# Adjacency tiles loaded in two halves each, with some ScalarE and VectorE work reordered, in a two-layer graph network kernel

## The chip, the cores and the metric

One Trainium2 chip, 8 cores. Each core runs the same program on one batch element; nothing is exchanged between cores. The time is device microseconds of the slowest core.

## The reference, cut to what matters

Batch 8, 1024 nodes, 128 features, all float32. Two layers, each followed by a residual sum and a layer norm.

```
# layer 0: attention; idx1, idx2 fold the node pairs so that row i of e has the logits of
# nodes 2i and 2i+1; softmax runs over axis 1
h   = x @ others_weight
e   = leaky_relu(u1[:, idx1] + u2[:, idx2], 0.1)
att = softmax(where(adj > 0, e, NEG_BIG), axis=1)
x   = layernorm(x + att @ h + x @ self_weight)
# layer 1: a gated graph network, 5 steps, with in_matrix = out_matrix = adj
for _ in range(5):
    m  = adj @ h                       # both halves of av
    z  = sigmoid([m, m] @ w3.T + b3 + u3);  r = sigmoid([m, m] @ w4.T + b4 + u3)
    hv = tanh([m, m] @ w5.T + b5 + (r * h) @ u5.T + c5)
    h  = (1 - z) * h + z * hv
x = layernorm(x + h)
```

## The kernel before, in words

The transposed adjacency matrix (1024 x 1024, 4 MB) lies in memory as eight tiles of 128 rows, 4 KB a row. SyncE loads the first head weights, `x`, the other head weights and then the eight tiles into `adj_in` (L266 to L270), all in one queue. Behind them, in the same queue, it issues for each tile a copy of its columns 0 to 511 from `adj_in` to `adjT` (`turn_low`, L273), when the tile has landed; the gate weights are loaded between the fourth and the fifth of these copies (L277). The columns of a tile from 512 on ("upper") are written to `adjT` by ScalarE (`round_high`, L438), which also gives the row sum `deg`.

The attention stage takes the tiles t = 0 to 7 one after the other, in a pipeline over four engines whose orders are written out by hand, with semaphores between them:

- GpSimd: `mark_absent(t)` (L308) turns columns 0 to 511 of the tile ("lower") into the large number `absent`. It is three tiles ahead (`AHEAD`, L27). Then, per tile, `scale_h` (L346, `hs`), `mark_absent(t + 3)`, `weigh_high` (L353, `g_hi`), `shared_weight` (L359, `weight`), in the loop of L364.
- VectorE (loop of L665): `logits(t)` (L619, with the minimum), `totals(t - 1)` (L640), `own_absent(t + 1)` (L604, needs `deg`), `invert(t - 1)` (L645, `rtotal`), `own_column`, `extras`, `weigh_low(t - 2)` (L657, `g_lo`).
- ScalarE (L451 to L468): `row_logits` (L426) of either half of the rows, needed by the logits of tiles 0 to 3 and 4 to 7; `round_high(t)`; `exponentials(t)` (L448, `prob` and its row sum); `copy_h` (L443), the copy of `h` of tiles 0 to 3 and 4 to 7 that `scale_h` reads.
- TensorE (L975): per tile eight products `lower_rows` (L949), one `without_neighbours` (L958) and two products `upper_rows` (L969) with the upper columns in `adjT`.

Then comes the layer norm, and the second layer, whose first product is that of L995 with `hN_hi`: five steps of products of the adjacency with the state, split in a high and a low part, and of the gates. Its order on TensorE stands in L1126 to L1212.

The parts of the order that the change touches:

```
row_logits(0); own_logits(0); round_high(0); copy_h(0); round_high(1); exponentials(0)
own_logits(1); round_high(2); exponentials(1); row_logits(1); round_high(3)
exponentials(2); copy_h(1); then round_high(t + 1), exponentials(t) for t = 3 to 7
```

## Time and profile before

| what | value |
|---|---|
| median of 3 runs | 118.92 us (118.85 to 128.56) |
| the profiled execution's own time | 118.52 us |
| its span, slowest core (core 4) | 116.7 us (cores: 115.3 to 116.7) |
| TensorE busy | 109.0 us, 93% |
| VectorE, ScalarE, GpSimd busy | 69.8, 65.9, 52.7 us |
| mean granted TensorE clock, core 4 | 0.983 |
| landing of an adjacency tile, median after its issue | 11.7 us |
| landing of a copy `adjT<-adj_in`, median | 8.2 us |

The span goes from a core's first to its last instruction; the run's own time is that of the slowest core with what lies around it. Engines work side by side, so their busy times don't add up. In the rows below, each timeline line is one instruction (or several of a kind, "x8"): its start, its duration, its engine, the line of the kernel, the operation, what it writes and reads. In brackets stands how long the engine sat idle just before, and what ended that.

### The profile page before, as it was taken

Reading aid. Unit: us, or ns where it says so; the run is one execution under the profiler, and the core shown is the slowest. Engines: PE = TensorE matmul, PEld = TensorE weight load, DVE = VectorE, ACT = ScalarE, POOL = GpSimd, SP = SyncE. Lnnn points to the kernel's source line nnn. Section 1 sums busy time; section 2 is a strip of 40 time slices with the busy share of each in tenths; the row PEclk is TensorE's granted clock in tenths of the full one; section 3 lists DMA queues with packets and bytes.
Section 4 is the critical chain, followed back from the end, with each engine's and each line's share of the span. In section 5 each row is a group of like instructions: output and inputs, shape, how many; then the busy total and the mean of one; then the engine's idle time right before and its main releaser. Section 6 shows DMA issues by size and latency. Waiting matters only on the chain.

```text
span 116.7 us, 1737 instructions; the slowest of 8 cores (115.3 to 116.7 us)
## 1 busy us (share of the span) xinstructions
PE 109.0 (93%) x546; PEld 87.5 (75%) x546; DVE 69.8 (60%) x225; ACT 65.9 (56%) x143; POOL 52.7 (45%) x85
## 2 busy tenths in 40 slices
PE   6999969999999999999999999999999999999900
PEld 6989738999686877787777877778878788785800
DVE  0202679988993379722897426776157962246980
ACT  4007699874865877424767227683247842454980
POOL 3004278979544640970316910439404099626000
PEclk9999999999999999999999999999999999999985
DMA  4489999991000000000000000000000000000005
GB/s 37 123 280 320 327 334 353 407 372 43 0 3 6 0 0 0 0 0 0 0 3 0 6 0 0 0 0 0 0 0 0 6 0 0 0 0 0 0 0 180
DMA packets 3608, 8.16 MB, mean 70 GB/s; under 512 B 528, under 2 KB 1168, under 8 KB 3600
## 3 DMA queue, kind: packets, MB, share of 16 engines
q1 hardware_dynamic: 3456, 8.00, 21.2%
q8 instruction: 4, 0.07, 0.2%
q10 hardware_dynamic: 144, 0.07, 0.2%
q14 instruction: 4, 0.03, 0.1%
HBM read 5.44 MB, written 0.52 MB: 51 GB/s over the span
## 4 chain that ended last, share of the span: by engine, by line
PE 77%; DMA 9%; ACT 5%; DVE 3%; SPq 2%; issue 1%; DVEq 0%
PE bank L995 32%; DMA adj_in<-adj_turned 9%; PE bank L1008 6%; PE bank L949 6%; PE bank L1005 6%; PE bank L1004 6%; PE bank L969 4%; PE bank L1065 4%; PE bank L1016 2%; PE bank L1014 2%; PE bank L1023 2%; PE bank L1053 2%; PE bank L1049 2%; PE bank L1048 2%; ACT adj_in L567 2%; PE bank L1058 1%
## 5 line engine op out<-in xcount | busy, mean ns | idle before, releaser
L995 PE MATMUL bank<-adjT,hN_hi 128*128 128x512 f32 x80 | 23.8, 396 | 0.0
L995 PE MATMUL bank<-adjT,hN_lo 128*128 128x512 f32 x80 | 23.1, 401 | 0.0
L391 POOL TENSOR_TENSOR adj_in<-adj_in,hT 128x512 f32<-128x512 f32 x6 | 7.8, 1293 | 27.0 <-ACT adj_in L521 27.0
L995 PEld LDWEIGHTS bank<-adjT,hN_hi 128*128 128x128 f32 x80 | 15.0, 188 | 3.2
L995 PEld LDWEIGHTS bank<-adjT,hN_lo 128*128 128x128 f32 x80 | 14.6, 188 | 3.4 <-DVE hN_lo L716 0.3
L758 DVE TENSOR_TENSOR m_lo<-bank,m_hi 128x512 fp32r<-128x512 f32 x10 | 6.9, 689 | 11.8 <-ACT m_hi L507 11.8
L507 ACT ACTIVATE m_hi<-bank 128x512 fp32r<-128x512 f32 x10 | 6.0, 599 | 13.1 <-PE bank L995 13.1
L1004 PE MATMUL bank<-m_hi,gate_hi 128*128 128x512 f32 x29 | 12.6, 434 | 0.0
L1008 PE MATMUL bank<-m_lo,gate_hi 128*128 128x512 f32 x29 | 11.6, 400 | 0.0
L1005 PE MATMUL bank<-m_hi,gate_lo 128*128 128x512 f32 x29 | 11.5, 395 | 0.0
L386 POOL TENSOR_TENSOR hT_lo<-hT,hT_hi 128x512 fp32r<-128x512 f32 x8 | 10.3, 1290 | 0.7
L535 ACT ACTIVATE hN_hi<-bank 128x256 fp32r<-128x256 f32 x16 | 5.7, 384 | 8.3 <-PE bank L1065 8.3
L949 PEld LDWEIGHTS bank<-hs,prob 128*128 128x128 f32 x64 | 8.1, 191 | 1.7 <-POOL hs L346 1.4
L529 ACT ACTIVATE bank<-bank,bias 128x256 f32<-128x256 f32 x20 | 8.1, 445 | 2.3 <-PE bank L1058 1.6
L781 DVE TENSOR_TENSOR bank<-adj_in,bank 128x256 f32<-128x256 f32 x16 | 6.8, 426 | 4.2 <-ACT bank L529 4.2
L949 PE MATMUL bank<-hs,prob 128*128 128x128 f32 x64 | 8.7, 279 | 0.6 <-POOL hs L346 0.6
L511 ACT ACTIVATE adj_in<-bank,bias 128x512 f32<-128x512 f32 x8 | 5.5, 689 | 6.3 <-PE bank L1008 6.3
L791 DVE TENSOR_TENSOR hN_lo<-bank,hN_hi 128x256 fp32r<-128x256 f32 x16 | 6.0, 418 | 3.7 <-ACT hN_hi L535 3.7
L898 PE MATMUL bank<-ones 128*128 128x128 f32 x30 | 6.3, 396 | 1.0 <-POOL ones L292 1.0
L785 DVE TENSOR_TENSOR hT<-adj_in,bank 128x256 f32<-128x256 f32 x16 | 6.7, 421 | 0.6
L516 ACT ACTIVATE adj_in<-bank,bias 128x512 f32<-128x512 f32 x10 | 6.8, 682 | 0.1
L1008 PEld LDWEIGHTS bank<-m_lo,gate_hi 128*128 128x128 f32 x29 | 5.4, 188 | 1.8 <-DVE m_lo L758 0.7
(142 smaller groups left out, 227.7 us busy)
## 6 DMA issues: line engine op xcount, KB each, us to landing
adj_in<-adj_turned SPq DMA_DIRECT2D x8, 512.0 KB, 11.7
adjT<-adj_in SPq DMA_DIRECT2D x8, 256.0 KB, 8.2
xT<-x_turned SPq DMA_DIRECT2D x1, 512.0 KB, 6.3
gate_in<-gate_w SPq DMA_DIRECT2D x1, 512.0 KB, 8.5
out<-adj_in SPq DMA_DIRECT2D x1, 256.0 KB, 2.2
head_in<-head SPq DMA_DIRECT2D x1, 128.0 KB, 7.2
out<-adj_in SPq DMA_DIRECT2D x1, 128.0 KB, 2.0
head_in<-head SPq DMA_DIRECT2D x1, 65.0 KB, 2.6
```

The source lines that it names most:

```text
L386: pool.tensor_tensor(hT_lo[u][:], src[:], hT_hi[u][:].bitcast(F32), ALU.subtract)\
L391: pool.tensor_tensor(rest[u], rest[u], before(n)[u][:], ALU.mult).then_inc(rest_ready[u], 1)
L516: act.activation(z[u], bG[u][:], ACT.Sigmoid, bias=bias[:, 0:1]).then_inc(z_ready[u], 1)
L529: act.activation(last_step(u, p) if n == STEPS - 1 else turned(u, p), bC[u][:, part(p)], ACT.Tanh, bias=bias[:, 2:3])\
L758: dve.tensor_tensor(m_lo[u][:], bM[u][:], m_hi[u][:].bitcast(F32), ALU.subtract)\
L781: dve.tensor_tensor(turned(u, p), z[u][:, part(p)], turned(u, p), ALU.mult)\
L785: dve.tensor_tensor(hT[u][:, part(p)], rest[u][:, part(p)], turned(u, p), ALU.add)\
L949: i = pe.matmul(y0(q), prob[:, t, q * P:(q + 1) * P], hs[:, t, :], start=False, stop=t == NT - 1, skip_group_check=True)
L995: i = pe.matmul(bM[o][:], part[k][:, q, :], adjT[:, k * HT + q, cols(o)], start=(first and part is parts[0] and q == 0), stop=(last and pa ...
L1004: pe.matmul(dst, gate_hi[:, gate, :], hi, start=first, stop=False, skip_group_check=onto)
L1005: pe.matmul(dst, gate_lo[:, gate, :], hi, start=False, stop=False, skip_group_check=onto)
L1008: return pe.matmul(dst, gate_hi[:, gate, :], lo, start=False, stop=last, skip_group_check=onto)
```

## The change

Each adjacency tile is loaded by two transfers of 256 KB, first the columns 512 to 1023, then the columns 0 to 511, each with its own semaphore. `round_high` waits for the first, `mark_absent` and the copies of SyncE for the second. On ScalarE `row_logits(1)` moves ahead of `round_high(2)`, and `copy_h(1)` ahead of `exponentials(2)`. On VectorE the inverses of tiles 0 and 1 stand right behind their totals; the others stay where they were.

```
--- before.py
+++ after.py
@@ -120,6 +120,7 @@
         head_loaded = sem("head_loaded")
         x_loaded = sem("x_loaded")
         adj_loaded = [sem(f"adj_loaded_{t}") for t in range(NT)]
+        upper_loaded = [sem(f"upper_loaded_{t}") for t in range(NT)]
         gates_loaded = sem("gates_loaded")
         const_ready = sem("const_ready")
         ws1_ready = sem("ws1_ready")
@@ -267,7 +268,8 @@
                 sp.dma_start(xT[:], x_turned).then_inc(x_loaded, 16)
                 sp.dma_start(head_in[:, FIRST:HEAD], head[:, FIRST:HEAD]).then_inc(head_loaded, 16)
                 for t in range(NT):
-                    sp.dma_start(adj_in[:, t, 0:N], adj_turned[t * P:(t + 1) * P, :]).then_inc(adj_loaded[t], 16)
+                    sp.dma_start(adj_in[:, t, H:N], adj_turned[t * P:(t + 1) * P, H:N]).then_inc(upper_loaded[t], 16)
+                    sp.dma_start(adj_in[:, t, 0:H], adj_turned[t * P:(t + 1) * P, 0:H]).then_inc(adj_loaded[t], 16)
                 def turn_low(t):
                     sp.wait_ge(adj_loaded[t], 16)
                     sp.dma_start(adjT[:, t, 0:H].bitcast(F32), adj_in[:, t, 0:H]).then_inc(low_copied[t // HT], 16)
@@ -434,7 +436,7 @@
 
                 def round_high(t):
 
-                    act.wait_ge(adj_loaded[t], 16)
+                    act.wait_ge(upper_loaded[t], 16)
                     act.activation(adjT[:, t, H:N + 1], adj_in[:, t, H:N + 1], ACT.Identity, accum_out=deg[:, t:t + 1])\
                        .then_inc(deg_ready, 1)
 
@@ -456,12 +458,12 @@
                 round_high(1)
                 exponentials(0)
                 own_logits(1)
+                row_logits(1)
                 round_high(2)
                 exponentials(1)
-                row_logits(1)
                 round_high(3)
+                copy_h(1)
                 exponentials(2)
-                copy_h(1)
                 for t in range(HT - 1, NT):
                     if t + 1 < NT:
                         round_high(t + 1)
@@ -668,11 +670,13 @@
                         logits(t)
                     if one:
                         totals(t - 1)
+                    if one and t <= 2:
+                        invert(t - 1)
                     if t + 1 < NT:
                         own_absent(t + 1)
                     if now and t % 2 == 1:
                         mark_empty(t // 2)
-                    if one:
+                    if 2 < t <= NT:
                         invert(t - 1)
                     if t + 1 < NT:
                         own_column(t + 1)
```

## Rows read from the trace of the kernel before

**Rows 1.** The list of cores: span in us, mean granted TensorE clock.

```profile
core 0: 116.0 us, clock 0.984
...
core 4: 116.7 us, clock 0.983
```

**Rows 2.** The chain of waits of core 4: start us, us, what.

```profile
3.06 11.01 DMA adj_in<-adj_turned
...
14.08 0.72 ACT adjT L438 x2
...
29.69 0.93 PE bank L995 x4
```

**Rows 3.** Busy time by stretch, core 4: us, engines busy (instructions), PEclk, DMA share, GB/s.

```profile
40.00:60.00 20.00, 20.00 (x91) 15.79 (x90) 13.30 (x28) 11.39 (x22) 7.64 (x7) 1.00 0.00 0
```

**Rows 4.** Timeline of GpSimd, core 4: start us, us, engine, line, operation, tiles.

```profile
14.13 0.62 POOL L308 TENSOR_SCALAR absent<-adj_in 128x512 f32<-128x512 f32 x1 [2.09 <-DMA adj_in<-adj_turned]
15.23 0.37 POOL L346 TENSOR_SCALAR hs<-h,rtotal 128x128 f32<-128x128 f32 x1 [0.48 <-DVE rtotal L645]
15.57 0.62 POOL L308 TENSOR_SCALAR absent<-adj_in 128x512 f32<-128x512 f32 x1
16.16 0.37 POOL L353 TENSOR_SCALAR g_hi<-hs,prob 128x128 fp32r<-128x128 f32 x1
16.52 0.27 POOL L359 TENSOR_SCALAR weight<-prob,rtotal 128x1 f32<-128x1 f32 x1
...
17.33 0.62 POOL L308 TENSOR_SCALAR absent<-adj_in 128x512 f32<-128x512 f32 x1
...
22.34 0.62 POOL L308 TENSOR_SCALAR absent<-adj_in 128x512 f32<-128x512 f32 x1
```

**Rows 5.** Timeline of VectorE, core 4.

```profile
13.35 0.27 DVE L640 TENSOR_SCALAR total<-prob,extra,psum_ 128x1 f32<-128x1 f32 x1
...
14.98 0.16 DVE L645 RECIPROCAL rtotal<-total 128x1 f32<-128x1 f32 x1
...
15.37 0.75 DVE L619 CUSTOM_DVE_ANT_0 nlogit<-bank,absent,nlogit 128x512 f32<-128x512 f32 x1
...
17.11 0.34 DVE L657 SCALAR_TENSOR_TENSOR g_lo<-bank,weight,g_hi 128x128 fp32r<-128x128 f32 x1
17.37 0.74 DVE L619 CUSTOM_DVE_ANT_0 nlogit<-bank,absent,nlogit 128x512 f32<-128x512 f32 x1
```

**Rows 6.** Timeline of ScalarE, core 4.

```profile
15.42 0.57 ACT L426 ACTIVATE bank<-bank 128x512 f32<-128x512 f32 x1
15.93 0.61 ACT L438 ACTIVATE adjT<-adj_in 128x513 fp32r<-128x513 f32 x1
...
17.25 0.57 ACT L443 ACTIVATE h<-bank 128x512 f32<-128x512 f32 x1
```

**Rows 7.** Issues of SyncE, core 4, in three stretches.

```profile
2.11 5.34 SPq L270 DMA_DIRECT2D adj_in<-adj_turned  x8
...
15.34 0.47 SPq L273 DMA_DIRECT2D adjT<-adj_in  x1
...
20.89 0.46 SPq L273 DMA_DIRECT2D adjT<-adj_in  x1
```

**Rows 8.** Timelines of core 0 (GpSimd, TensorE), then of core 4 (TensorE).

```profile
21.39 0.62 POOL L308 TENSOR_SCALAR absent<-adj_in 128x512 f32<-128x512 f32 x1 [0.33 <-DMA adj_in<-adj_turned]
...
28.59 1.10 PE L995 MATMUL bank<-adjT,hN_hi 128*128 128x512 f32 x4
...
29.53 1.09 PE L995 MATMUL bank<-adjT,hN_hi 128*128 128x512 f32 x4
```

**Rows 9.** DMA of core 4: 8 to 18, 21 to 22.2, and a stretch from 22.6.

```profile
DMA packets 887, 3.22 MB, mean 322 GB/s; under 512 B 97, under 2 KB 102, under 8 KB 887
...
DMA packets 245, 0.46 MB, mean 386 GB/s; under 512 B 29, under 2 KB 29, under 8 KB 245
...
22.60:23.60 1.00, 1.00 (x9) 0.96 (x9) 1.00 (x7) 0.85 (x3) 0.98 (x4) 1.00 1.09 421
```

More of the change, by code:

```diff
@@ L122, in build_program @@
         adj_loaded = [sem(f"adj_loaded_{t}") for t in range(NT)]
+        upper_loaded = [sem(f"upper_loaded_{t}") for t in range(NT)]
         gates_loaded = sem("gates_loaded")
@@ L269, in _ @@
                 for t in range(NT):
-                    sp.dma_start(adj_in[:, t, 0:N], adj_turned[t * P:(t + 1) * P, :]).then_inc(adj_loaded[t], 16)
+                    sp.dma_start(adj_in[:, t, H:N], adj_turned[t * P:(t + 1) * P, H:N]).then_inc(upper_loaded[t], 16)
+                    sp.dma_start(adj_in[:, t, 0:H], adj_turned[t * P:(t + 1) * P, 0:H]).then_inc(adj_loaded[t], 16)
                 def turn_low(t):
@@ L435, in round_high @@
                 def round_high(t):
-                    act.wait_ge(adj_loaded[t], 16)
+                    act.wait_ge(upper_loaded[t], 16)
                     act.activation(adjT[:, t, H:N + 1], adj_in[:, t, H:N + 1], ACT.Identity, accum_out=deg[:, t:t + 1])\
@@ L458, in _ @@
                 own_logits(1)
+                row_logits(1)
                 round_high(2)
                 exponentials(1)
-                row_logits(1)
                 round_high(3)
+                copy_h(1)
                 exponentials(2)
-                copy_h(1)
                 for t in range(HT - 1, NT):
@@ L670, in _ @@
                         totals(t - 1)
+                    if one and t <= 2:
+                        invert(t - 1)
                     if t + 1 < NT:
@@ L674, in _ @@
                         mark_empty(t // 2)
-                    if one:
+                    if 2 < t <= NT:
                         invert(t - 1)
```

## The prediction

> **What bounds the kernel now.** I read four views in this order. The list of cores gives 116.0 us to core 0 and 116.7 us to core 4 [rows 1]; the whole time is that of the slowest core (here core 4), so each step must be asked of more than one core. The chain of waits of core 4 then shows three parts [rows 2]: 11.01 us of the adjacency load, until 14.07; some ScalarE and VectorE work; and TensorE work from there, with the first product of the second layer (L995) in the chain at 29.69. Behind that point TensorE is full: in the stretch 40 to 60 it is busy for 20.00 of 20.00 us at clock 1.00 [rows 3]. So nothing the change does can shorten what comes after 29.7. It can only move its start. The span less the start of the first L995 is 116.7 - 29.53 = 87.2 us on core 4, and 116.0 - 28.59 = 87.4 us on core 0 [rows 1, 8]. I count on 87.3.
>
> What sets that start? GpSimd's order of work tells it best. In it every tile passes through `scale_h`, `mark_absent` (three tiles ahead), `weigh_high`, `shared_weight`. On core 4 one round of these four takes 0.34 + 0.59 + 0.36 + 0.26, about 1.55 us, where GpSimd waits for nobody: 15.23 to 15.57, 15.57 to 16.16, 16.16 to 16.52, and the 0.27 of the weight [rows 4]. I call it the beat. From the mark of tile 7 to the first L995 there are 29.53 - 22.34 = 7.19 us on core 4 and 28.59 - 21.39 = 7.20 us on core 0 [rows 4, 8]. That equality is the handle of the whole sum: **span = start of the last mark + 7.2 + 87.3**, on either core. The last mark has two possible bounds: GpSimd's beat, and the landing of tile 7. On core 4 tile 7 had landed at 20.89, where SyncE's copy waits for it [rows 7], 1.45 us before it was marked: core 4 is bound by the beat. On core 0 the mark stood idle 0.33 us for the load and began at 21.39 [rows 8]: core 0 is bound by the load.
>
> **The change part by part.**
>
> 1. *The inverses of tiles 0 and 1 behind their totals.* Core 4's first reciprocal starts at 14.98 [rows 5], because `own_absent(2)` stands before it and waits for the row sum of tile 2. Its input, the total of tile 0, was there at 13.35 + 0.27, so it will run at about 13.7. `scale_h(0)`, 0.25 behind it at 15.23, then waits for GpSimd alone: the mark of tile 2 starts at 14.13, when the low half is there, and the beat from mark to next operation is 0.59 (15.57 to 16.16) [rows 4]. So `scale_h(0)` starts at 14.73, 0.50 earlier. Cost: the reciprocal must now wait for its total on VectorE, about the total's own 0.27 us, twice. Queued behind it is `own_absent`, which each time waits for ScalarE's rounding anyway (that of tile 3 starts at 15.93 now [rows 6]); that wait hides it. At tile 0 it hides all of it; at tile 1 the rounding comes earlier (point 3), and `own_absent(3)` would run at 16.0 in place of 15.8. Nothing waits for that before 16.6 (point 4).
>
> 2. *GpSimd from there.* The mark of tile 3 could follow 0.34 after `scale_h(0)` (15.23 to 15.57), at 15.07, but it needs the low half of tile 3, landed at 15.34 [rows 7]. It starts at 15.40, only 0.17 earlier. Then +0.59 weigh 15.99, +0.36 weight 16.35, +0.26 `scale_h(1)` 16.61 (its inverse is there now), +0.34 mark of tile 4 at 16.95, against 17.33 [rows 4]: 0.38 earlier. Another round of the beat, 1.55, gives the mark of tile 5 at 18.5, of tile 6 at 20.05 and of tile 7 at **21.65**, 0.69 earlier than 22.34.
>
> 3. *ScalarE.* `row_logits(1)` (0.57) and `copy_h(1)` (0.57) cost the same as before [rows 6]; they move. The first now fills time in which ScalarE waited for tile 2, and so `round_high(3)` no longer has it ahead: with the upper half of tile 2 landed by about 13.3 (my estimate: half of the 1.63 us that 524 KB take at 322 GB/s [rows 9], before 14.08 [rows 2]), the rounding of tile 3 goes from 15.93 to about 14.8. `round_high(2)` itself would be pushed back only on a core where that upper half is there before 13.4; the bound is the 0.57 of the row logits. `copy_h(1)` now stands before `exponentials(2)`, whose result ends near 16.7 and is wanted by `totals(2)` at about 17.6. This cover is 0.9 us. If it were gone, at most 0.57 would show. No transfer is issued by ScalarE here.
>
> 4. *VectorE.* `logits(2)` can follow the mark of tile 2 at 14.8, against 15.37 [rows 5]. `weigh_low(0)`, now 17.11, will wait for the weight of tile 0 (16.35 + 0.27 = 16.62) and `logits(3)` follows 0.26 later, 16.9 against 17.37 [rows 5]. Thus GpSimd's gain is taken up by VectorE. If the upper half of tile 2 came hardly earlier than the low one, `logits(2)` would start at 15.3, but `weigh_low(0)` and all behind it would keep these times. What is late next is the low half, not the upper.
>
> 5. *SyncE and the load.* Eight more issues precede the first copy of a low half. The eight of now take 5.34 us, 0.67 each [rows 7]; sixteen end near 2.11 + 10.7 = 12.8 us, so the first copy, now issued when tile 0 has landed, goes out later. The queue hides it: it holds the adjacency tiles ahead of that copy until 20.9. A half tile is issued in 0.67 and moved in 0.8, so the queue doesn't run dry. The bytes are equal; rows of 4 KB become two of 2 KB. While the tiles load, core 4 moves 322 GB/s in packets nearly all of 4 KB. Later, in copies of 2 KB packets within the chip, its engines move 386, and in a mixture with the gate weights 421 [rows 9]. So 2 KB packets can be handled faster than the tiles come now, and the lower bound of the cost is 0. The upper one, if the engines' handling set the pace: 4.19 MB at 386 instead of 421 GB/s, 10.9 - 10.0 = 0.9 us on the last landing. I take 0.2, near the lower end, since 322 lies well below both.
>
> By the Trainium skill (DMA: Bandwidth & Descriptors, Where 436 GB/s comes from) a core gets about 358 GB/s from memory when its neighbour streams too; 322 here is under it, and by that rule the split costs nothing and the sum would be 0.2 better. The Trainium skill (DMA: Bandwidth & Descriptors, Why small descriptors are slow) also charges a fixed overhead for each packet; were the engines the limit, the sum would be that of the upper end, 119.1.
>
> **Sum.** Core 4: last mark 21.65, span 21.65 + 7.2 + 87.2 = 116.0. Core 0: last mark 21.39 + 0.2 = 21.6, span 116.0 + 0.2 = 116.2. The slowest core goes from 116.7 to 116.2: 0.5 us off. The profiled execution, 118.52 us, would be 118.0; it lies 0.4 under the median of the runs, 118.92, and so I predict **118.4**. Bounds of this case: load cost 0 gives 118.2, load cost 0.9 gives 118.92 - 116.7 + 116.9 = 119.1.
>
> **Rivals.**
>
> - *The load takes it all* (chance 0.22). On cores such as core 0 the last low half sets the span, and moving the upper half ahead helps nobody. With a cost of 0.5 to 0.9 on the last landing, core 0 ends at 116.5 to 116.9: 118.7 to 119.1. For it: core 0's idle time before its last mark. Against it: 322 against 386.
> - *Slower: waiting is paid per packet* (0.15). Under load a 4 KB packet takes 16 x 4096 / 322e3 = 204 ns, at 421 GB/s 156 ns: 48 ns of waiting. If each 2 KB packet paid that too, it would take 85 + 48 = 133 ns, a row 266, 31% over 204. The eight tiles, 13.0 us now, would take 17.0, the last mark of core 0 would slip by 4.0, and the span would be 120: 122.2 us. Half that effect gives 120.2. It turns the sign as soon as the last low half lands 0.7 us later than now. Against it: the stream is deep (all eight tiles are issued by 2.11 + 5.34 = 7.5 us [rows 7]), so waits overlap.
> - *Each transfer has an unhidden fixed cost* (0.03). Eight more at, say, 0.3 us (a fifth of the 1.63 us of a tile) would be 2.4 us: 120.6. Against it: the tiles follow each other at 322 GB/s without a gap. The Trainium skill (DMA: Bandwidth & Descriptors, Bandwidth) says to batch transfers to 1 MiB or more; here that rule speaks against halves of 256 KB, but not for queued ones as far as rows 9 tell.
> - *More than the sum* (0.05): smaller transfers make the slowest DMA engine lag less, so all low halves land 0.3 to 0.5 earlier, and both bounds move: 117.8 to 118.1.
>
> The forecast itself (gain 0.3 to 0.75) has 0.55. **Range:** its own is 118.15 to 118.7; with the first rival, the one of more gain and the lighter half of the slower one it is 117.9 to 119.6, which leaves out about 0.13. A measurement of this kernel tells about 2% (2.4 us) from no change. Over 2% faster (below 116.5) would need TensorE's own stretch to shrink: 0.01. Over 2% slower (above 121.3) needs three quarters of the per-packet effect: 0.04. Within: 0.95.
>
> **What would show it.** Right: the first `hs` 0.6 behind the start of the mark of tile 2, where it is 1.1 now; last mark between 21.3 and 21.8 on all cores, some with an idle time ended by the load; first L995 still 7.2 behind it; spans of the cores closer together, the slowest by 116.2. Wrong: last mark later than 22 with DMA as releaser (load slowed), GB/s in 8 to 18 under 300; or distance from last mark to L995 other than 7.2 (then another engine has become the bound); or 87.3 changed.

## The result, and the profile after

The changed kernel takes 119.29 us in the median of 22 runs (118.52 to 122.22), the kernel before 118.74 in 22 runs beside it (118.23 to 128.56). The ratio is 1.0051, interval 1.0032 to 1.0070: **slower by half a per cent**, where 0.5 us of gain was forecast. Runs in which the cores of one half of the chip had a lower granted clock and a longer span, or that took over 1.5% longer than the fastest of their kernel, are left out of the ratios and means. Beside the time I use the mean of the eight cores' spans, averaged over the runs (the core mean), since it varies less: 116.73 +- 0.04 us after, and 116.27 +- 0.02 for the kernel before, in 88 runs of it beside the experiments (of those beside the change the spans weren't kept). What follows "+-" is one standard error. The mean span of the slowest core is 117.5 after and 117.0 in those 88.

The list of cores of the changed kernel (span, granted TensorE clock), to be read against [rows 1]. The profiled execution took 118.83 us.

```profile
core 0: 117.0 us, clock 0.996
core 1: 115.7 us, clock 0.993
...
core 4: 116.8 us, clock 0.989
```

Core 0, which was to end at 116.2, ends at 117.0. Core 4, the one the forecast was built on, is as long as before (116.8 against 116.7). They fail in different ways.

**Core 0: the tiles are late.** Timeline of its GpSimd (start us, duration us, what; in brackets the idle time ahead), as in [rows 4, 8], and its first second-layer product:

```profile
13.87 0.62 POOL L310 TENSOR_SCALAR absent<-adj_in 128x512 f32<-128x512 f32 x1 [1.28 <-DMA adj_in<-adj_turned]
14.47 0.37 POOL L348 TENSOR_SCALAR hs<-h,rtotal 128x128 f32<-128x128 f32 x1
15.76 0.62 POOL L310 TENSOR_SCALAR absent<-adj_in 128x512 f32<-128x512 f32 x1 [0.92 <-DMA adj_in<-adj_turned]
...
17.65 0.62 POOL L310 TENSOR_SCALAR absent<-adj_in 128x512 f32<-128x512 f32 x1 [0.34 <-DMA adj_in<-adj_turned]
...
19.55 0.62 POOL L310 TENSOR_SCALAR absent<-adj_in 128x512 f32<-128x512 f32 x1 [0.35 <-DMA adj_in<-adj_turned]
...
22.70 0.62 POOL L310 TENSOR_SCALAR absent<-adj_in 128x512 f32<-128x512 f32 x1
```

```profile
29.89 0.86 PE L999 MATMUL bank<-adjT,hN_hi 128*128 128x512 f32 x3
```

The first `hs` is 0.60 behind the mark of tile 2, as forecast. Then the mark of tile 3 waits 0.92 us for its low half, the next two 0.34 and 0.35. The last mark is at 22.70, and from there the handle holds: 7.19 to L999, 87.1 more to the end.

**Core 4: the beat gained, and it was taken back behind it.** Its GpSimd, with TensorE's first product of the second layer below:

```profile
12.80 0.62 POOL L310 TENSOR_SCALAR absent<-adj_in 128x512 f32<-128x512 f32 x1 [1.24 <-DMA adj_in<-adj_turned]
...
21.31 0.62 POOL L310 TENSOR_SCALAR absent<-adj_in 128x512 f32<-128x512 f32 x1
...
26.53 1.00 POOL L316 TENSOR_TENSOR gate_sum<-gate_in 128x384 f32<-128x384 f32 x1 [0.66 <-DMA bias_in<-gate_b]
...
29.57 1.01 POOL L337 TENSOR_TENSOR gate_lo<-gate_sum,gate_hi 128x384 fp32r<-128x384 f32 x1
```

```profile
28.49 1.09 PE L999 MATMUL bank<-adjT,hN_hi 128*128 128x512 f32 x4
...
35.58 0.73 PE L999 MATMUL bank<-adjT,hN_lo 128*128 128x512 f32 x2 [0.18 <-DVE hN_lo L720]
```

The last mark is 1.03 earlier than in [rows 4], L999 1.04 earlier than in [rows 8] (21.31 + 7.18 = 28.49). But from there to the end it takes 88.3 us and not 87.2. GpSimd had to wait 0.66 us for the gate biases, which stand in SyncE's queue behind the tiles; so its `gate_lo` fell on VectorE's `hN_lo`:

```profile
29.62 1.24 DVE L720 TENSOR_TENSOR hN_lo<-x,hN_hi 128x256 fp32r<-128x256 f32 x1
```

The same operation takes 0.54 to 0.56 us on the seven other cores. Here it ends 0.28 us behind the end of `gate_lo` (30.86 against 30.58), and so it does on every core: 0.27 to 0.30 in all 32 that the profiles of before, after and the two with the orders alone show. So its end follows that of GpSimd's operation, and its length is what lies between. The last section has the cases that separate this from a mere coincidence of two regular orders. The layer norm is then 0.7 late and TensorE with it. Compared with core 1 of the same execution, whose L999 starts at 28.57, core 4 has lost 0.78 by the products of L1090 (109.55 against 108.85); the other 0.4 come behind these. Over all eight cores this is an exception: in the execution before no core waits for the biases, in the changed one this one does.

**All cores together.** The trace records when each transfer has landed. Mean over the eight cores, in us:

| | tile 2 | tile 3 | tile 4 | tile 5 | tile 6 | tile 7 | last mark | first L995/L999 |
|---|---|---|---|---|---|---|---|---|
| before | 13.07 | 14.47 | 16.10 | 17.61 | 19.37 | 20.91 | 21.54 | 28.74 |
| after, low halves | 13.41 | 15.01 | 16.58 | 18.02 | 20.11 | 21.52 | 21.87 | 29.08 |
| after, upper halves | 12.76 | 14.35 | 15.79 | 17.34 | 19.44 | 20.76 | | |

Each low half, the late part of each tile, lands 0.3 to 0.7 later than the whole tile did. The last mark is only 0.33 later. Before, it came 0.63 behind the landing of tile 7 in the mean, now 0.35, so part of the delay was taken from that slack (in split_only below, without the orders, it comes 0.28 behind, so this is not the orders' work). L999 is 0.34 later; core 4's 1.0 adds 0.12 to the mean. That is the 0.46 by which the mean span of this execution grew (116.05 to 116.51). The page of the profile (core 0, the slowest) shows what the load does; GB/s in 40 slices of 2.9 us, and the packets:

```profile
GB/s 31 133 325 206 327 309 345 406 387 120 0 3 6 0 0 0 0 0 0 0 3 0 6 0 0 0 0 0 0 0 0 6 0 0 0 0 0 0 0 179
DMA packets 4760, 8.16 MB, mean 70 GB/s; under 512 B 656, under 2 KB 1296, under 8 KB 4752
```

The fourth slice (8.8 to 11.7 us) moves 206 GB/s, where 322 was the pace of the tiles in [rows 9]. Later slices are as fast as ever. Over 8 to 18 us the eight cores now move 282 to 302 GB/s, where it was 306 to 330: the sign "under 300" that the prediction named for a load slowed down. So the question for the experiments: what in "two transfers per tile" costs 0.6 us on the last tile, and where is the gain of the orders.

### The profile page after: what moved, and what is told of

Its sections match the earlier page's. It is cut to its first block, busy times and chain, and to the rows that moved or that the text cites. A ratio compares the mean times of both kernels' runs of the same rounds, so it can differ in the third digit from the quotient of the medians.

```text
span 117.0 us, 1745 instructions; the slowest of 8 cores (115.7 to 117.0 us)
## 1 busy us (share of the span) xinstructions
PE 109.2 (93%) x546; PEld 87.6 (75%) x546; DVE 70.4 (60%) x225; ACT 65.9 (56%) x143; POOL 52.6 (45%) x85
## 4 chain that ended last, share of the span: by engine, by line
PE 74%; DMA 7%; issue 4%; POOL 4%; DVE 3%; ACT 2%; SPq 2%; POOLq 0%; DVEq 0%
PE bank L999 32%; DMA adj_in<-adj_turned 7%; PE bank L1012 6%; PE bank L1009 6%; PE bank L1008 6%; PE bank L953 4%; PE bank L1069 4%; PE bank L973 3%; PE bank L1020 2%; PE bank L1018 2%; PE bank L1027 2%; PE bank L1057 2%; PE bank L1053 2%; PE bank L1052 2%; ACT adj_in L569 2%
## 5 line engine op out<-in xcount | busy, mean ns | idle before, releaser
L999 PE MATMUL bank<-adjT,hN_hi 128*128 128x512 f32 x80 | 23.7, 396 | 0.0
L999 PE MATMUL bank<-adjT,hN_lo 128*128 128x512 f32 x80 | 23.1, 401 | 0.0
L999 PEld LDWEIGHTS bank<-adjT,hN_hi 128*128 128x128 f32 x80 | 15.0, 188 | 3.1
L999 PEld LDWEIGHTS bank<-adjT,hN_lo 128*128 128x128 f32 x80 | 14.6, 188 | 3.4 <-DVE hN_lo L720 0.3
L513 ACT ACTIVATE adj_in<-bank,bias 128x512 f32<-128x512 f32 x8 | 5.5, 689 | 6.3 <-PE bank L1012 6.3
L310 POOL TENSOR_SCALAR absent<-adj_in 128x512 f32<-128x512 f32 x8 | 5.0, 619 | 5.9 <-DMA adj_in<-adj_turned 5.9
L450 ACT ACTIVATE prob<-nlogit,nmax 128x513 f32<-128x513 f32 x8 | 5.8, 720 | 2.2 <-DVE nmax L621 2.1
```

The source lines that it names most:

```text
L999: i = pe.matmul(bM[o][:], part[k][:, q, :], adjT[:, k * HT + q, cols(o)], start=(first and part is parts[0] and q == 0), stop=(last and pa ...
```

## The experiments

Fifteen experiments with fourteen kernels (orders_only was run twice). "Orders" stands for the three moves of the change on ScalarE and VectorE. The first table has the times; "core mean" is the mean span as above, and "tile 7 lands" is the mean of the eight cores in one traced execution (the low half, where there are two). One trace is a weak witness for that: the same kernel gave 20.74 and 21.04, and the same loads 21.52 and 21.94. What a part costs is read from the core means. The core mean of the kernel before, on the same chips, was 116.23 to 116.29.

| kernel | loads of a tile | packets | orders | ratio [interval] | core mean | tile 7 lands |
|---|---|---|---|---|---|---|
| after | 2 column halves | 2 KB | yes | 1.0051 [1.0032, 1.0070] | 116.73 +- 0.04 | 21.52 |
| orders_only | 1 | 4 KB | yes | 0.9991 [0.9958, 1.0024] | 116.14 +- 0.05 | 20.74 |
| orders_again | 1 | 4 KB | yes | 0.9998 [0.9975, 1.0021] | 116.20 +- 0.03 | 21.04 |
| split_only | 2 column halves | 2 KB | no | 1.0043 [1.0007, 1.0080] | 116.74 +- 0.06 | 21.94 |
| one_2k | 1, packed source | 2 KB | yes | 1.0018 [0.9989, 1.0047] | 116.36 +- 0.06 | 21.18 |
| packed | 2, packed source | 2 KB | yes | 1.0003 [0.9959, 1.0047] | 116.38 +- 0.07 | 21.35 |
| one_1k | 1, packed source | 1 KB | yes | 1.0119 [1.0079, 1.0160] | 117.19 +- 0.10 | 22.60 |
| split_from_4 | 2 for tiles 4 to 7 | 4, 2 KB | yes | 1.0025 [0.9994, 1.0056] | 116.64 +- 0.05 | 21.44 |
| padded | 2, source rows 4352 B | 2 KB | yes | 1.0081 [1.0045, 1.0117] | 116.88 +- 0.05 | 21.97 |
| pitch_8k | 1, source rows 8 KB apart | 4 KB | yes | 1.0378 [1.0323, 1.0433] | 120.07 +- 0.05 | 25.13 |
| rows_64 | 2 of 64 rows | 4 KB | yes | 1.0470 [1.0415, 1.0524] | 120.99 +- 0.14 | 26.02 |
| low_first | 2, low half first | 2 KB | yes | 1.0081 [1.0047, 1.0115] | 117.08 +- 0.04 | 21.76 |
| upper_by_act | 2 queues | 2 KB | yes | 1.0458 [1.0391, 1.0525] | 120.02 +- 0.09 | 22.18 |
| light_before | less to load | | no | 0.9945 [0.9906, 0.9984] | 115.74 +- 0.04 | |
| light_orders | less to load | | yes | 0.9954 [0.9911, 0.9997] | 115.57 +- 0.06 | |
| light_invert | less to load | | inverses | 0.9930 [0.9890, 0.9970] | 115.62 +- 0.03 | |

### One part alone: the orders, the split

**orders_only** and **orders_again** (the same kernel, for a second profile and more runs):

```diff
                 own_logits(1)
+                row_logits(1)
                 round_high(2)
                 exponentials(1)
-                row_logits(1)
                 round_high(3)
+                copy_h(1)
                 exponentials(2)
-                copy_h(1)
...
+                    if one and t <= 2:
+                        invert(t - 1)
...
-                    if one:
+                    if 2 < t <= NT:
                         invert(t - 1)
```

> The adjacency tiles are loaded whole, as before; the orders of ScalarE and VectorE are those of the change. Theory 1 (the split loads slow the stream, the orders are good): the first scaled h starts 0.5 us earlier behind the mark of tile 2, the last mark of the cores that are bound by GpSimd's beat comes up to 0.7 us earlier (mean of the cores 21.54 to about 21.2), ratio to the kernel before 0.995 to 0.998, landings unchanged. Theory 2 (the moved row logits and copy of h, or the reciprocal that waits for its total, cost it): as slow as the change, ratio 1.003 to 1.007, and the last marks late with landings unchanged.

> The same kernel as in the run with the orders alone: whole tiles, the change's orders of ScalarE and VectorE. If the orders are a gain of 0.3 us in the mean of the cores' last marks, as the first look showed (21.23 against 21.54), they show it again, 21.1 to 21.3, with a ratio of 0.997 to 0.999. If that look was chance: last marks at 21.5, ratio 1.000.

**split_only:**

```diff
-  sp.dma_start(adj_in[:, t, 0:N], adj_turned[t * P:(t + 1) * P, :]).then_inc(adj_loaded[t], 16)
+  sp.dma_start(adj_in[:, t, H:N], adj_turned[t * P:(t + 1) * P, H:N]).then_inc(upper_loaded[t], 16)
+  sp.dma_start(adj_in[:, t, 0:H], adj_turned[t * P:(t + 1) * P, 0:H]).then_inc(adj_loaded[t], 16)
...
-                    act.wait_ge(adj_loaded[t], 16)
+                    act.wait_ge(upper_loaded[t], 16)
```

> Two transfers for each tile, upper columns first, with the orders of the kernel before. Theory 1: the low halves land later from tile 2 on (tile 7 by 0.6 to 0.8 us in the mean of the cores), last marks at 21.9 to 22.2, ratio 1.005 to 1.010, slower than the change itself since the orders' gain is missing. Theory 2: ratio 0.997 to 1.000.

Measured: the orders alone change nothing that shows in the time, and 0.09 +- 0.05 us in the core mean (116.17 over both against 116.26 beside them). The split alone costs 0.44 +- 0.07 in the core mean (116.74 against 116.29 beside it); with the orders 116.73, without 116.74. **The loss is the split's**, 0.56 measured against the orders alone, and the orders do little with or without it. The last marks, 21.23 in the mean of the first trace and 21.63 in the second against 21.54 before, say the same: by what was expected of orders_again, the 0.3 of the first was chance. And split_only, expected to be slower than the change, is as slow.

Why do they do little? GpSimd of core 1 of orders_only, where tile 2 landed late and the later ones early:

```profile
13.54 0.62 POOL L308 TENSOR_SCALAR absent<-adj_in 128x512 f32<-128x512 f32 x1 [1.45 <-DMA adj_in<-adj_turned]
14.13 0.37 POOL L346 TENSOR_SCALAR hs<-h,rtotal 128x128 f32<-128x128 f32 x1
14.81 0.62 POOL L308 TENSOR_SCALAR absent<-adj_in 128x512 f32<-128x512 f32 x1 [0.31 <-DMA adj_in<-adj_turned]
...
21.24 0.62 POOL L308 TENSOR_SCALAR absent<-adj_in 128x512 f32<-128x512 f32 x1
```

From the mark of tile 2 to the last one it takes 7.70 us; on core 4 of the kernel before it was 8.21 [rows 4]. The gain is real there, 0.5. But in the mean over the cores this way is 8.40 us before, and 8.40 and 8.47 in the two traces with the orders. On some cores of the same kernel a landing decides in its place; core 6 of orders_again:

```profile
20.79 0.37 POOL L346 TENSOR_SCALAR hs<-h,rtotal 128x128 f32<-128x128 f32 x1
22.16 0.62 POOL L308 TENSOR_SCALAR absent<-adj_in 128x512 f32<-128x512 f32 x1 [0.99 <-DMA adj_in<-adj_turned]
```

On others GpSimd has marked tile 2 before the first inverse is ready, and `hs` waits for that. It comes 0.6 to 0.7 behind the mark of tile 2 on nine of the sixteen cores of the two traces, and 0.9 to 1.4 on the other seven, with an idle time of 0.3 to 0.8 ended by the reciprocal.

The slowest core, which is the time, has 116.93 us in the mean over both, and 117.0 in the runs of before beside them.

### Less to load: what the orders are worth without the load in their way

The edit for **light_before**, **light_orders** (with the orders) and **light_invert** (with the inverses alone). Of tiles 3 to 7 the upper columns are not loaded; their rounding reads those of tile 2 in their place, so what these three kernels return is not the reference's result.

```diff
-  sp.dma_start(adj_in[:, t, 0:N], adj_turned[t * P:(t + 1) * P, :]).then_inc(adj_loaded[t], 16)
+  c = slice(0, N if t < 3 else H)
+  sp.dma_start(adj_in[:, t, c], adj_turned[t * P:(t + 1) * P, c]).then_inc(adj_loaded[t], 16)
...
-  act.activation(adjT[:, t, H:N + 1], adj_in[:, t, H:N + 1], ACT.Identity, accum_out=deg[:, t:t + 1])\
+  act.activation(adjT[:, t, H:N + 1], adj_in[:, min(t, 2), H:N + 1], ACT.Identity, accum_out=deg[:, t:t + 1])\
```

> The kernel before with a lighter load: of tiles 3 to 7 only the low halves are loaded, and their roundings read the upper half of tile 2 instead, so the numbers that come out are not the reference's; every engine has the same instructions. From tile 3 on no mark waits for its tile. Both theories: the last mark is bound by GpSimd's beat, 8.2 us behind the mark of tile 2 as on core 4 of the kernel before (22.34 against 14.13), on all cores; ratio to the kernel before 0.993 to 0.998.

> The same lighter load (tiles 3 to 7 without their upper halves) with the change's orders of ScalarE and VectorE. Theory A (the orders are worth 0.5 to 0.7 us, but in the real load the landings take them back): last mark 7.4 to 7.7 us behind the mark of tile 2, ratio to the light kernel before 0.994 to 0.996. Theory B (the orders gain nothing, because the scaled h comes no earlier): 8.1 to 8.2 us, ratio 1.000.

> The same lighter load with only the two inverses moved, ScalarE's order as before. If the inverses carry most of the gain: last mark within 0.2 us of the run with both orders. If ScalarE's moved row logits are needed too (the rounding of tile 3 is still late): a gain of at most 0.2 us over the light kernel before.

Measured: 0.55 us off the core mean by the lighter load alone, and 0.17 +- 0.07 more by the orders. With the inverses alone 0.12 +- 0.05, which can't be told from that. In the time itself the orders show no gain (0.9945 without, 0.9954 with them, where 0.994 to 0.996 between the two was expected). The traces (of executions that took 120.79 us for light_before, 119.83 for light_orders, 117.71 for light_invert) show the way from the mark of tile 2 to the last mark. It is 8.21 to 8.69 us in light_before, and the inverses alone leave it at 8.21 to 8.47. With all orders four cores need 7.71 to 7.82 and the other four 8.42 to 8.87, the mean 8.17 against 8.35. The 7.4 to 7.7 that were expected if the orders are worth 0.5 to 0.7 are touched at their upper edge by four cores. GpSimd of core 1 of light_orders shows the beat and where part of my 0.69 is:

```profile
13.57 0.62 POOL L309 TENSOR_SCALAR absent<-adj_in 128x512 f32<-128x512 f32 x1 [1.22 <-DMA adj_in<-adj_turned]
...
16.11 0.37 POOL L347 TENSOR_SCALAR hs<-h,rtotal 128x128 f32<-128x128 f32 x1 [0.34 <-DVE rtotal L646]
...
17.84 0.37 POOL L347 TENSOR_SCALAR hs<-h,rtotal 128x128 f32<-128x128 f32 x1 [0.19 <-DVE rtotal L646]
...
21.33 0.62 POOL L309 TENSOR_SCALAR absent<-adj_in 128x512 f32<-128x512 f32 x1
```

Where no tile is late, the second and the third `hs` wait for their inverses. The third is that of tile 2, which the change leaves in its old place: 0.19 of the 0.69 stays there. On the four cores that gain nothing the first `hs` itself waits, as on core 0 for 0.60 us:

```profile
12.05 0.62 POOL L309 TENSOR_SCALAR absent<-adj_in 128x512 f32<-128x512 f32 x1 [0.71 <-DMA adj_in<-adj_turned]
13.27 0.37 POOL L347 TENSOR_SCALAR hs<-h,rtotal 128x128 f32<-128x128 f32 x1 [0.60 <-DVE rtotal L646]
```

Its tile 2 is marked at 12.05, and VectorE is not done with the total of tile 0 until 12.97. **So the orders gain the 0.5 only where the total of tile 0 is done by the time tile 2 is marked**, as on core 4 of the kernel before (13.62 and 14.13).

### What about the split costs: count, packets or the source

In **packed** and **one_2k** the host lays the transposed adjacency out in two blocks, one of the lower and one of the upper columns. In packed each half tile is then one stretch of 256 KB. one_2k has eight transfers as before, of 2 KB packets. **one_1k** has four blocks and 1 KB packets. All three have the orders.

```diff
-    adj_turned = nc.dram_tensor("adj_turned", [N, N], F32, kind="ExternalInput").ap()
+    adj_turned = nc.dram_tensor("adj_turned", [2, N, H], F32, kind="ExternalInput").ap()
...
# packed
+  sp.dma_start(adj_in[:, t, H:N], adj_turned[1, t * P:(t + 1) * P, :]).then_inc(upper_loaded[t], 16)
+  sp.dma_start(adj_in[:, t, 0:H], adj_turned[0, t * P:(t + 1) * P, :]).then_inc(adj_loaded[t], 16)
# one_2k
+  sp.dma_start(adj_in[:, t, 0:N].rearrange("p (a c) -> p a c", a=2),
+               adj_turned[:, t * P:(t + 1) * P, :].rearrange("a p c -> p a c")).then_inc(adj_loaded[t], 16)
# one_1k: the same with [4, N, N // 4] and a=4
```

> The change, but the upper and the lower columns lie in two separate blocks of the source, so that each of the sixteen transfers reads 256 KB in one piece. If reading 2 KB out of every 4 KB of the source makes the dip of the moved GB/s between 9 and 12 us (about 210 in the mean of the cores, against 310): the dip is gone, as in the run with one transfer of 2 KB packets, the low half of tile 7 lands at 21.0 to 21.2 in the mean, ratio 0.999 to 1.002. If the number of transfers or their issues make it: the dip stays, landing at 21.5 to 21.9, ratio 1.004 to 1.006.

> Eight transfers as before, one for a tile, but the two halves of a row lie in separate blocks of the source, so that all packets are of 2 KB; orders of the change. If the packet size slows the stream: the landing of tile 7 comes 0.6 to 0.8 us later than in the run with whole rows, ratio to that run 1.004 to 1.008. If the number of transfers and their issues does it: as the run with the orders alone, within 0.2%.

> Orders of the change, eight transfers, one for a tile, from four blocks of the source, so that all packets are of 1 KB: the packet's suspected price doubled twice. If each packet has a fixed price of its own beside the memory's pace, whole tiles, 2 KB and 1 KB packets land tile 7 at steps that grow: 20.8, 21.2, about 22 us in the mean of the cores, ratio to the kernel before 1.007 to 1.013. If the memory's pace covers the packets' handling: 21.2 again, ratio 1.000 to 1.002.

Measured, in the core mean against the orders alone (116.17): packed 0.21 +- 0.08, one_2k 0.19 +- 0.07, one_1k 1.02 +- 0.11. **The count of transfers costs nothing that shows** (sixteen or eight, 116.38 and 116.36). **Smaller packets cost** 0.2 at 2 KB and 1.0 at 1 KB. And the changed kernel lies another 0.35 +- 0.08 above packed, which differs from it in nothing but the place of the rows in memory. Either expectation had put the whole loss on one cause; each of two has a part. Busy time in the stretch 9 to 12 us, core 6 (us, engines, PEclk, DMA share, GB/s): before, after, packed.

```profile
9.00:12.00 3.00, 3.00 (x22) 2.48 (x22) 2.25 (x9) 2.69 (x8) 1.12 (x2) 1.00 0.92 307
```

```profile
9.00:12.00 3.00, 3.00 (x21) 2.48 (x22) 1.73 (x8) 2.55 (x8) 0.94 (x2) 1.00 0.76 206
```

```profile
9.00:12.00 3.00, 3.00 (x22) 2.58 (x22) 1.52 (x7) 2.55 (x8) 1.24 (x2) 1.00 1.01 322
```

The dip to 206 GB/s (199 to 267 on the eight cores, 277 to 324 before) belongs to reading 2 KB out of every 4 KB of the source. On this core the DMA share falls to 0.76 (0.76 to 0.97 on the eight, 0.92 to 1.05 before), so its engines lacked packets in part; packed, with as many transfers and as many packets, has 1.01.

### Does the dip hang on SyncE's issues, or on the pitch of the rows

Four kernels, all with the orders. **upper_by_act:** ScalarE issues the upper halves ahead of its loop. **split_from_4:** tiles 0 to 3 whole. **padded:** source rows 4352 B apart. **pitch_8k:** whole tiles, source rows 8 KB apart.

```diff
# upper_by_act: SyncE issues the low halves alone
+  for t in range(NT):
+      act.dma_start(adj_in[:, t, H:N], adj_turned[t * P:(t + 1) * P, H:N]).then_inc(upper_loaded[t], 16)
# split_from_4
+  if t < HT:
+      sp.dma_start(adj_in[:, t, 0:N], adj_turned[t * P:(t + 1) * P, :]).then_inc(adj_loaded[t], 16)
+  else:  # the two halves, as in the change
# padded
+    adj_turned = nc.dram_tensor("adj_turned", [N, N + 64], F32, kind="ExternalInput").ap()
# pitch_8k: loads adj_turned[t * P:(t + 1) * P, 0:N]
+    adj_turned = nc.dram_tensor("adj_turned", [N, 2 * N], F32, kind="ExternalInput").ap()
```

> The change, but the eight upper halves are issued by ScalarE's queue from the start, where it is idle, and the low halves by SyncE's, so that all sixteen issues end by about 7.5 us and not at 12.2. If issues that run beside the stream make the dip: it is gone, low half of tile 7 at 21.0 to 21.2. If the source's pattern makes it: the dip stays. ScalarE's first work must not come later than 8.8 us.

> The change, but tiles 0 to 3 are loaded whole and only tiles 4 to 7 in halves. If the halves' own transfer makes the dip: none at 9 to 12 us, when whole tiles pass, and one later, when tiles 4 and 5 pass (14 to 17). If late issues make it: a dip while SyncE issues, to about 10.5 us. Low half of tile 7 at 21.1 to 21.4, ratio 1.000 to 1.003.

> The change, with 64 more floats between the rows of the source, a pitch of 4352 bytes in place of 4096; the padding isn't read. If the even pitch sends all rows of one half to the same places of the memory, the dip is gone or much smaller, and tile 7's low half lands at 21.2 to 21.4, ratio 0.999 to 1.002. If leaving out every second piece is enough by itself: the dip stays, ratio 1.004 to 1.006.

> Orders of the change, eight transfers of whole tiles in packets of 4 KB, but the rows of the source lie 8 KB apart, so that every second 4 KB is left out. If leaving out pieces of the source at a power-of-two pitch makes the dip: moved GB/s fall to 200 to 260 for some 3 us of the load, tile 7 lands 0.5 us or more later than 20.8. If it is bound to the halves (2 KB of 4 KB): no dip, as the orders alone.

Measured, stretches of core 6 again: split_from_4 in 9 to 12 and in 15 to 18, then pitch_8k in 9 to 12, padded in 9 to 12 and 12 to 15.

```profile
9.00:12.00 3.00, 3.00 (x23) 2.48 (x22) 1.48 (x8) 2.05 (x6) 1.24 (x2) 1.00 1.02 315
...
15.00:18.00 3.00, 2.06 (x13) 1.56 (x12) 2.39 (x16) 2.67 (x8) 1.15 (x4) 1.00 0.86 202
```

```profile
9.00:12.00 3.00, 3.00 (x23) 2.48 (x22) 0.27 (x2) 1.06 (x3) 0.62 (x1) 1.00 1.03 180
```

```profile
9.00:12.00 3.00, 3.00 (x23) 2.48 (x22) 2.14 (x9) 2.80 (x9) 1.13 (x2) 1.00 0.95 309
12.00:15.00 3.00, 2.96 (x21) 2.29 (x20) 2.72 (x15) 3.00 (x9) 1.61 (x4) 1.00 0.99 287
```

The dip moves with the halves: in split_from_4 it comes when tiles 4 and later are loaded. There all transfers are long issued, and in upper_by_act too the dip is there (157 to 195 GB/s in 8 to 12 us) though ScalarE is through with its issues by 6.2 and SyncE by 7.0 to 8.5. So it isn't SyncE's pace. Leaving out every second 4 KB of the source with full 4 KB packets and eight transfers (pitch_8k) makes a far deeper one, 156 to 180 GB/s on the eight cores in 9 to 12 us (332 to 393 in 12 to 15, and 188 to 247 in 15 to 18), and costs 3.9 us. Padding the rows removes the dip (293 to 316) but not the loss: padded has no faster stretch afterwards, while the changed kernel moves 357 GB/s in 12 to 15 us and padded 294 (mean of the cores), and both land tile 7 late. **So the loss comes with reading pieces that have gaps between them, at each of the three pitches tried, and the dip is only the shape it has at two of them.** It isn't in proportion to their number: split_from_4, with half of them, costs 0.47 +- 0.06 of the 0.56. upper_by_act itself is slow for other reasons. The upper halves overtake `x` and the head weights in the shared engines, and the first product with `x` starts at 8.58 in the mean of the cores instead of 6.95, on the slowest one, core 2, at 9.78. That core then lost 3.0 us more between its last mark and L999, with a granted clock of 0.56 to 0.58 in 20 to 28 us, after TensorE had been busy for 2.55 of the 4.00 us before.

### Size by rows, and the order of the halves

**rows_64** (two transfers of 64 rows with 4 KB packets; waits count 32) and **low_first** (the change with the two issues swapped):

```diff
# rows_64
+  for k in range(2):
+      r = slice(k * 64, k * 64 + 64)
+      sp.dma_start(adj_in[r, t, 0:N], adj_turned[t * P + k * 64:t * P + k * 64 + 64, :]).then_inc(adj_loaded[t], 16)
# low_first
+  sp.dma_start(adj_in[:, t, 0:H], adj_turned[t * P:(t + 1) * P, 0:H]).then_inc(adj_loaded[t], 16)
+  sp.dma_start(adj_in[:, t, H:N], adj_turned[t * P:(t + 1) * P, H:N]).then_inc(upper_loaded[t], 16)
```

> Two transfers for each tile, each of 64 rows of 4 KB, both waited for by everybody; orders of the change. If the number of transfers and issues slows the stream: landing of tile 7 0.6 to 0.8 us later, ratio to the run with the orders alone 1.004 to 1.008, and a dip of the moved GB/s between 9 and 12 us as in the change. If the 2 KB packets do it: as the orders alone, within 0.2%.

> The change with the lower columns of each tile ahead of the upper ones. If GpSimd's marks wait for the low halves, as in the change (idle time ended by the load before marks 1 to 5): the low halves land 0.6 to 0.8 us earlier than in the change, the marks have no more such idle time after tile 2, and the last mark is bound by the beat and by the roundings, 21.0 to 21.4 in the mean: ratio 0.997 to 1.001. If the upper halves and the orders of ScalarE are what counts: as slow as the change or slower, 1.004 or more.

rows_64 was meant to tell the count of transfers from the packet size, and can't: it moves a flat 243 GB/s (mean of the cores, 8 to 18 us), a cost of its own. Core 6, 9 to 12 us:

```profile
9.00:12.00 3.00, 3.00 (x22) 2.47 (x22) 1.25 (x5) 1.53 (x6) 0.62 (x1) 1.00 1.04 234
```

By the Trainium skill (SBUF — State Buffer, Door 1: The DMA port swizzle) 64 neighbouring partitions reach half of the ports; the trace's 243 against 306 to 330 on the cores of the kernel before, with 128 partitions, agrees in direction.

low_first came out at 1.0081, where 0.997 to 1.001 was expected if the low halves alone counted. With the low half first, the upper halves land last, at 22.55 for tile 7, and the roundings and `own_absent` behind them wait. So the order of the halves in the change is the better one, by 0.35 us of core mean. But against a whole tile it brings nothing: packed, upper half first, equals one_2k, whole tiles of equal packets.

## Why the prediction was wrong

The time is in the range, and on the other side of no change than the forecast. Two steps of the sum failed: the load's term, put at 0.2, was 0.56; and the beat's gain of 0.5 to 0.7, read on one core of one execution, was 0.1 over all.

- **Handle** (span = last mark + 7.2 + 87.3): the 7.2 held on all eight cores (7.18 to 7.25). The 87.3 held on seven (87.1 to 87.6); core 4's 88.3 was the kind of failure named at the end of the prediction, another engine behind the handle. It came from the gate biases, at the end of the same queue. I had asked of the later issues only whether the queue would hide them, not who waits for the last of them.
- **Points 1 and 2, inverse and beat**: in the changed kernel the first `hs` came 0.6 behind the mark of tile 2 on seven of eight cores. Where tile 2 was late the gain was 0.5, not 0.69; 0.19 is the wait for the inverse of tile 2, and 0.05 a slip in the sum (16.95 and three beats of 1.55 are 21.60, not 21.65). That `scale_h(0)` waits for GpSimd alone was read from core 4, whose tile 2 came late, at 14.1. With whole tiles and the orders, seven of sixteen cores still waited 0.3 to 0.8 there for the inverse.
- **The sum over the cores was the step that lost the gain.** I took the landing of tile 7 on core 4 (20.89, 1.45 ahead of its mark) as that core's property. It was that of one execution: with the loads unchanged and only the orders moved, core 4's tile 7 landed at 21.80 and 21.70 in the two profiles, its last mark stood at 21.88 and 22.65, and it was the slowest core in both. Over 24 runs of the kernel before, each of the eight cores was the slowest in one to five, their means lie between 116.2 and 116.4 us with deviations of 0.4 to 0.7, and the slowest is 0.8 above the mean of its run. So no core is bound by the beat or by the load for good: what is late on it changes from run to run, and the core with the longest delay sets the time. On core 4 that was tile 7 in the first of those two profiles (the mark waited 1.27 us for it), and two inverses and tile 4 in the second. The orders alone gave 0.09 us, where 0.5 was forecast. What makes the slowest core is read from the profiled executions; the other runs have spans and no trace.
- **Point 5, the load, taken at 0.2.** This is the step that brought the loss. By itself it doesn't turn the sign: with 0.6 for 0.2 the prediction's own sum gives core 0 116.6 and core 4 116.0, 0.1 less than the 116.7 of before. It takes the missing gain of the step above as well. The last low half landed 0.61 later in the profile, and the split costs 0.56 us of span: about 0.2 for 2 KB packets (one_2k, packed) and 0.35 for pieces with gaps between them. The first is what I took; the argument for it was wrong: that 322 lies below 386 doesn't make the smaller packets free, since those of 2 KB cost 0.2 and those of 1 KB 1.0 us. The second term wasn't in the sum at all: 386 GB/s in [rows 9] were copies within the chip, which say nothing of how memory is read. The Trainium skill (DMA: Bandwidth & Descriptors, Where 436 GB/s comes from) gives a core about 358 GB/s from memory, and by that rule the split was free; the measurement decides against it. Nor is the figure a bound here: in 13 to 15 us of pitch_8k the eight cores moved 406 GB/s each in the mean, all of it tiles. The same page (Latency and other measured facts) tells of slow copies at large power-of-two row pitches, cured by a few KiB of padding. Here a pitch of 8 KB already gives 239 GB/s over 8 to 18 us in the mean of the cores, where whole tiles had 319, and 256 B of padding removed the dip and not the loss.
- **The issues**: sixteen issues ended at 12.2 on core 0 (11.7 on core 4), where 12.8 was estimated, and cost nothing by themselves. That step held.
- **The rivals.** "The load takes it all" is the nearest to what happened, with a loss above its price: 0.55 us slower, where it gave 0.2 faster to 0.2 slower (118.7 to 119.1 against 118.92). The 0.56 of the split lies in its 0.5 to 0.9, but it too counted on the gain on core 4. The per-packet rival had the right cause and the wrong size: at 2 KB it is 0.2 us, not 2 to 4. A fixed cost per transfer of the size named, 2.4 us for eight more, is excluded by packed against one_2k (0.03 +- 0.09).

**What stays open.** Why reading half of each row is slower than reading a packed block. The trace shows the DMA engines partly without packets in the dip (a share of 0.76 on core 6), but busy and slow in pitch_8k (1.03 at 180 GB/s); whether it is the memory's side or the making of the packets, no run here separates. Nor was a larger padding tried, or a padded source with whole rows. The 0.35 compares two kernels that ran on different chips; split_only, on a third, is as slow as the changed one. How often late biases cost something is open as well: a core waits for them by over 0.6 us in the profiles of after, packed and padded, one each, and three cores by 0.05 to 0.24 in split_from_4; none does in those of before and of the two kernels with the orders alone, nor in split_only. The one core of after is the only case with a loss behind it.

No kernel here that returns the reference's result beats the one before by more than the measurement can tell. The orders alone are as good, with a core mean 0.09 lower.

## What to carry to other kernels

When the time is the slowest of several cores that share a memory, ask of each bound what varies from run to run: a gain on the regular part (the beat) is lost on the core that has a late transfer, or that wasn't waiting there, and one execution's slack belongs to that execution. The eight cores of one profile show this before the change is made. Before a load is cut into column pieces, price the packet size and the gaps on the reading side, from transfers that read the same memory; if pieces are wanted, lay them out packed. And follow the queue to its last entry: a small late load (here 2.5 KB of biases) can move an operation onto another engine's.

## What the runs showed of the hardware that was not expected

- Sixteen transfers or eight make no difference once they are queued (116.38 and 116.36), while 2 KB taken from each 4 KB of memory costs 0.35 us on 4.2 MB, and 4 KB from each 8 KB costs 3.9.
- A GpSimd operation on two tensors can hold up one of VectorE. The more of `gate_lo` (1.01 us) is left when `hN_lo` starts, the longer `hN_lo` takes: 1.24 us when it starts 0.05 behind it (core 4 of after), 0.84 at 0.45 and 0.68 at 0.62 (cores 0 and 2 of split_from_4), 0.55 at 0.74 (the usual case), and 0.43 once `gate_lo` is over (core 3 of packed). Each time but the last it ends 0.28 behind `gate_lo`; so do 128 of the 136 cores in the 17 traces, within 0.02. On core 6 of packed and core 3 of padded the two start together, and there it is `gate_lo` that takes longer, 1.30 us. Core 0 of split_from_4, and core 6 of packed:

```profile
28.67 1.01 POOL L340 TENSOR_TENSOR gate_lo<-gate_sum,gate_hi 128x384 fp32r<-128x384 f32 x1
29.12 0.84 DVE L723 TENSOR_TENSOR hN_lo<-x,hN_hi 128x256 fp32r<-128x256 f32 x1
```

```profile
29.94 1.30 POOL L337 TENSOR_TENSOR gate_lo<-gate_sum,gate_hi 128x384 fp32r<-128x384 f32 x1
29.94 0.42 DVE L720 TENSOR_TENSOR hN_lo<-x,hN_hi 128x256 fp32r<-128x256 f32 x1
```

- TensorE's clock fell behind a short idle time. On core 3 of packed it was busy for 0.58 of the 2.00 us from 16.00 and then granted 0.62 and 0.53 of full speed in the next two stretches (the lower of its two levels, 1.2 of 2.4 GHz, from 18.46 to 21.88); from the last mark to L999 it took 8.69 us instead of 7.2, and this core set the time of that execution (118.1). Stretches of core 3 (us, engines busy, PEclk, DMA share, GB/s):

```profile
16.00:18.00 2.00, 0.58 (x2) 0.30 (x3) 0.52 (x2) 0.86 (x4) 1.85 (x5) 1.00 1.08 331
18.00:20.00 2.00, 2.00 (x12) 1.96 (x12) 2.00 (x12) 1.43 (x4) 1.90 (x6) 0.62 0.98 369
20.00:22.00 2.00, 2.00 (x9) 1.81 (x10) 2.00 (x15) 1.75 (x5) 1.98 (x6) 0.53 1.05 402
```
